# Normalisation ahead of a wait, and a rebuilt last stage with merged output, in a two-layer graph network on one core

### What does this kernel compute?

```python
def _sage(x, adj, Wr, Wx, b, mf):
    deg = jnp.clip(jnp.sum(adj, axis=-1, keepdims=True), 1.0, None)
    agg = jnp.einsum('bij,bjd->bid', adj, x) / deg
    out = agg @ Wr + x @ Wx + b
    nrm = jnp.maximum(jnp.linalg.norm(out, axis=-1, keepdims=True), NORM_EPS)
    return out / nrm * mf[..., None]
...
h = jnp.maximum(_layernorm(x, axis=-1), 0.0)
adj_d = _dilate(adj, mask)
h1 = _bn(relu(_sage(h,  adj_d, mf, Wr1, Wx1, b1)), g1, be1)
h2 = _bn(relu(_sage(h1, adj_d, mf, Wr2, Wx2, b2)), g2, be2)
h3 = _bn(relu(_sage(h2, adj_d, mf, Wr3, Wx3, b3)), g3, be3)
out = x + (concatenate([h1, h2, h3]) * mf @ Wl + bl) * mf
```

### Which lines change?

1. In the third stage, ScalarE normalises the input of graph p+1 before it waits for the second half of the aggregation, not after.
2. The rank term of the last stage, two float32 matmuls with 9 rows, becomes two float32r matmuls with 26 rows: `rho` and the fixed rows are each split into a high and a low part, and the products and the bias are laid out as rows. `setup` builds two small selection tables for it, and the last stage starts with more small VectorE operations.
3. In the last stage's loop ScalarE takes the square root before it copies the transposes, and VectorE takes the moments after the scales.
4. The jump products of the last three graphs are computed after the loop, one of them from a third buffer, and are left in PSUM, where their product with h3 is accumulated onto them.
5. The output part is merged into the last stage, with the three late graphs first. For three of the 16 graphs ScalarE scales the product and GpSimd adds it; VectorE does the other 13. The last graph is stored in two halves.

```diff
 FIRST = 10
+RANKS = 3 * NK + 2
...
+        C["sel"], C["own"] = sb("sel", [RANKS, NK]), sb("own", [RANKS, 2])
...
+            e.wait_ge(S["ident"], 1)
+            rest, diag = P.sb("rest", [RANKS, 1]), C["ident"][0:RANKS]
+            e.tensor_reduce(rest[:], diag[:, 3 * NK:RANKS], AXX, ALU.add).then_inc(S["sums"], 1)
+            e.tensor_reduce(C["sel"][:], diag[:, 0:3 * NK].rearrange("p (r k) -> p k r", k=NK), AXX, ALU.add).then_inc(
+                S["sums"], 1)
+            e.tensor_reduce(C["own"][:, 0:1], diag[:, 0:2 * NK], AXX, ALU.add)
+            e.tensor_reduce(C["own"][:, 1:2], diag[:, 2 * NK:3 * NK], AXX, ALU.add)
+            e.wait_ge(S["sums"], 2)
+            e.tensor_scalar(C["sel"][:], C["sel"][:], rest[:, 0:1], None, ALU.add).then_inc(S["sel"], 1)
...
                     elif j == 0:
                         e.wait_ge(E[f"a1st{m}"], 16 * G // 2)
-                    e.wait_ge(F["ag"], 2 * m + j + 1)
                     if j == 1 and p + 1 < G:
                         norm(p + 1)
+                    e.wait_ge(F["ag"], 2 * m + j + 1)
                     e.activation(a1[m % 2][:, half(j)], acc[j][:], ACT.Copy).then_inc(F["ev"], 1)
 
...
-def layer1_third(nc, A, C, S):
+def layer1_last(nc, A, C, S):
     with ExitStack() as ctx:
         P = Scope(nc, ctx, "c3", C["bank"][1])
-        E = P.sems("zi0 zi1 zi2 ai0 ai1 ai2 yi0 yi1 xi0 xi1 nz ny tz zt bs pr1 pr2 py c f sq cl nrm rn rm zr"
-                   " pb tb px out kbias krow ones tr rho")
+        E = P.sems("zi0 zi1 zi2 ai0 ai1 ai2 yi0 yi1 yi2 xi0 xi1 nz ny tz zt bs pr1 pr2 py c f sq cl nrm rn rm zr"
+                   " pb tb px out vh vl vb split krow tr rho jump h fin add sc addp store")
         zT, part = C["z3"], [p.rearrange("p (k d) -> p k d", d=128) for p in C["part"]]
         o = [P.sb(f"o{i}", [128, NK, 128]) for i in range(2)]
         z = [P.sb(f"z{i}", [128, NK, 128]) for i in range(2)]
         tb = P.sb("tb", [128, NK, 128])
         spare = [C["stage"][:, 2 * i:2 * i + 2, :].rearrange("p a b -> p (a b)") for i in range(2)]
-        yi = [spare[0], flat2(C["xt"])]
+        yi = [spare[0], flat2(C["xt"]), C["z3"][G - 1]]
         zi = [spare[1]] + [P.sb(f"zi{i}", [128, N])[:] for i in (1, 2)]
         ai = [flat2(C["h0"])] + [P.sb(f"ai{i}", [128, N])[:] for i in (1, 2)]
-        rhoT = [P.sb(f"rhoT{i}", [NK + 1, 128]) for i in range(2)]
-        krow = P.sb("krow", [NK + 1, NK, 128])
+        rhoT = [P.sb(f"rhoT{i}", [RANKS, 128], F32R) for i in range(2)]
+        rho3 = P.sb("rho3", [128, G, RANKS], F32R)
+        krow = P.sb("krow", [RANKS, NK, 128], F32R)
+        bh, ph = (o[1][0:RANKS, i, :].bitcast(F32R) for i in range(2))
+        bl, pl, mix = (o[1][0:RANKS, i, :] for i in range(2, 5))
         ss, s2, s3, rn, rm = (P.sb(n, [128, NK]) for n in ("rnss", "rns2", "rns3", "rnrn", "rm"))
         stats = P.sb("stats", [128, 2 * G, 6])
         p1, p2, py, pt = (P.ps(n, [128, NK, 128]) for n in ("p1", "p2", "py", "pt"))
-        fold3, fold_pe, fold_act, fold_dve = fold(P, C, stats, 3, None)
+        fold3, _, fold_act, fold_dve = fold(P, C, stats, 3, None)
+        LATE = G - 3
+        FINAL = [LATE, LATE + 1, LATE + 2] + list(range(LATE))
+        BANKS = [py, p2, p1, pt]
+        SCALED = (3, 7, 11)
+
+        def y_slot(n):
+            return 2 if n == LATE else n % 2
+
+        def y_count(n):
+            return 1 if n == LATE else n // 2 + 1 - (n % 2 == LATE % 2 and n > LATE)
+
+        def added(i):
+            return sum(k not in SCALED for k in range(i + 1)), sum(k in SCALED for k in range(i + 1))
 
         def sp(e):
             for n in range(G):
-                s, i = n % 3, n % 2
+                s = n % 3
                 if n == 2:
                     clear(e, C["bank"][0])
                 if n > 2:
                     e.wait_ge(E["py"], n - 2)
                 e.dma_start(zi[s], S["z2"][n]).then_inc(E[f"zi{s}"], 16)
                 e.dma_start(ai[s], S["ag2"][n]).then_inc(E[f"ai{s}"], 16)
-                if n > 1:
-                    e.wait_ge(E["py"], n - 1)
-                e.dma_start(yi[i], S["z1"][n]).then_inc(E[f"yi{i}"], 16)
+                if n > 1 and n != LATE:
+                    e.wait_ge(E["py"], n - 1 if n < LATE + 2 else LATE - 1)
+                e.dma_start(yi[y_slot(n)], S["z1"][n]).then_inc(E[f"yi{y_slot(n)}"], 16)
                 if n > 1:
                     e.wait_ge(E["px"], n - 1)
-                e.dma_start(C["part"][n], S["x1"][n]).then_inc(E[f"xi{i}"], 16)
+                e.dma_start(C["part"][n], S["x1"][n]).then_inc(E[f"xi{n % 2}"], 16)
+            for i, g in enumerate(FINAL):
+                by_dve, by_pool = added(i)
+                if i in SCALED:
+                    e.wait_ge(E["addp"], by_pool)
+                elif i < G - 1:
+                    e.wait_ge(E["add"], by_dve)
+                if i < G - 1:
+                    e.dma_start(A["out"][g], C["part"][g]).then_inc(E["store"], 16)
+                else:
+                    for j in range(2):
+                        e.wait_ge(E["add"], by_dve + j)
+                        e.dma_start(A["out"][g][:, half(j)], C["part"][g][:, half(j)]).then_inc(E["store"], 16)
+            e.wait_ge(E["store"], 16 * (G + 1))
 
         def pe(e):
             def turn(m):
                 e.wait_ge(E["zr"], m + 1)
                 e.wait_ge(E["rho"], min(m + 3, G))
+                if m:
+                    e.wait_ge(E["zt"], m)
                 for k in range(NK):
                     t = e.transpose(pt[:, k, :], z[m % 2][:, k, :], C["ident"][:])
                 t.then_inc(E["tz"], 1)
@@ -1745,7 +1786,18 @@
                     e.wait_ge(E["zt"], n - 2)
                 elif n:
                     e.wait_ge(E["rho"], n)
-                e.transpose(pt[0:NK, 0, :], C["rho"][:, n, :], C["ident"][:]).then_inc(E["tr"], 1)
+                else:
+                    e.wait_ge(E["split"], 4)
+                e.transpose(pt[0:RANKS, 0, :], rho3[:, n, :].bitcast(F32), C["ident"][:]).then_inc(E["tr"], 1)
+
+            def jump(n, to, done):
+                e.wait_ge(E["ny"], n + 1)
+                for k in range(NK):
+                    e.matmul(to[:, k, :], yi[y_slot(n)][:, blk(k)], C["W"][:, 9, :], start=(k % 4 == 0), stop=False,
+                             skip_group_check=True)
+                    t = e.matmul(to[:, k, :], zi[n % 3][:, blk(k)], C["W"][:, 10, :], start=False, stop=(n < LATE),
+                                 skip_group_check=True)
+                t.then_inc(E[done], 1)
 
             turn_rho(0)
             for n in range(G):
@@ -1771,31 +1823,45 @@
                 t.then_inc(E["pr1"], 1)
                 if n + 1 < G:
                     turn_rho(n + 1)
-                e.wait_ge(E["ny"], n + 1)
-                if n:
-                    e.wait_ge(E["out"], n)
-                for k in range(NK):
-                    e.matmul(py[:, k, :], yi[n % 2][:, blk(k)], C["W"][:, 9, :], start=True, stop=False,
-                             skip_group_check=True)
-                    t = e.matmul(py[:, k, :], zi[s][:, blk(k)], C["W"][:, 10, :], start=False, stop=True,
-                                 skip_group_check=True)
-                t.then_inc(E["py"], 1)
+                if n < LATE:
+                    if n:
+                        e.wait_ge(E["out"], n)
+                    jump(n, py, "py")
                 if n:
                     turn(n - 1)
+            e.wait_ge(E["out"], LATE)
+            jump(LATE, py, "jump")
+            e.wait_ge(E["c"], G)
+            jump(LATE + 1, p2, "jump")
             turn(G - 1)
+            e.wait_ge(E["f"], 8 * G)
+            jump(LATE + 2, p1, "jump")
+            for i, g in enumerate(FINAL):
+                to = BANKS[i % 4]
+                e.wait_ge(E["h"], i + 1)
+                if i == 3:
+                    e.wait_ge(E["zt"], G)
+                elif i > 3 and i - 4 in SCALED:
+                    e.wait_ge(E["sc"], added(i - 4)[1])
+                elif i > 3:
+                    e.wait_ge(E["add"], added(i - 4)[0])
+                for k in range(NK):
+                    t = e.matmul(to[:, k, :], zT[g][:, blk(k)], C["W"][:, 11, :], start=(i > 2), stop=True,
+                                 skip_group_check=True)
+                t.then_inc(E["fin"], 1)
 
         def act(e):
             def turn(m):
                 e.wait_ge(E["tz"], m + 1)
+                if m == G - 1:
+                    e.wait_ge(E["jump"], 1)
                 e.activation(zT[m], flat2(pt), ACT.Copy).then_inc(E["zt"], 1)
 
             def rho(n):
                 e.wait_ge(E["tr"], n + 1)
-                if n == 0:
-                    e.wait_ge(E["ones"], 1)
                 if n > 1:
                     e.wait_ge(E["pr2"], n - 1)
-                e.activation(rhoT[n % 2][0:NK, :], pt[0:NK, 0, :], ACT.Copy).then_inc(E["rho"], 1)
+                e.activation(rhoT[n % 2][:], pt[0:RANKS, 0, :], ACT.Copy).then_inc(E["rho"], 1)
 
             rho(0)
```

(139 more changed lines are left out.)

### Where does the old version spend its time?

The page is one execution under the profiler, slowest core; times in us unless marked ns, Lnnn a source line. Parts: engine busy times, 40 slices in busy tenths (PEclk is TensorE's granted clock), DMA queues, the critical chain, the costliest instruction groups (busy, mean ns, idle before and its releaser), DMA issues. The chain is left out here.

```text
span 2764.1 us, 41213 instructions
## 1 busy us (share of the span) xinstructions
PE 2661.3 (96%) x13446; PEld 1681.8 (61%) x13446; DVE 2182.7 (79%) x5589; ACT 1272.7 (46%) x3780; POOL 1070.0 (39%) x486
## 2 busy tenths in 40 slices
PE   6999999999999999999999989999999999998997
PEld 4666666666666666666666654555555555555886
DVE  5889999999888998999999868666666445654667
ACT  3555645665454454656554312333333344443664
POOL 4635344300143455740000005766666414342661
PEclk9999999999999999999999999999999999999998
DMA  6466365462283384572161123555555359995553
GB/s 239 149 214 193 106 211 161 123 210 77 63 268 122 106 280 154 156 234 86 55 198 66 30 67 142 197 197 199 197 198 198 115 208 371 374 371 209 214 199 123
DMA packets 321647, 489.17 MB, mean 177 GB/s; under 512 B 20496, under 2 KB 214416, under 8 KB 321424
## 3 DMA queue, kind: packets, MB, share of 16 engines
q1 hardware_dynamic: 321424, 486.43, 51.4%
HBM read 419.24 MB, written 67.11 MB: 176 GB/s over the span
## 5 line engine op out<-in xcount | busy, mean ns | idle before, releaser
L599 POOL TENSOR_SCALAR a_T<-stage 128x512 uint8<-128x512 f32 x256 | 515.1, 2021 | 698.9 <-DMA stage<-in_adjT 696.4
L679 PE MATMUL a_acc<-a_ew,a_Hr 128*128 128x512 f32 x1536 | 758.9, 602 | 0.0
L860 DVE TENSOR_TENSOR a_ew<-adj,a_cos 128x512 f32<-128x512 f32 x768 | 506.7, 681 | 37.2 <-PE a_cos L672 36.2
L670 PE MATMUL a_cos<-a_nh 128*128 128x512 f32 x768 | 407.9, 531 | 3.8 <-DVE a_nl L852 2.9
L1683 POOL TENSOR_TENSOR b_dsum<-adj 128x1024 f32<-128x1024 f32 x15 | 133.3, 8887 | 608.7 <-DVE adj L1591 608.7
L679 PEld LDWEIGHTS a_acc<-a_ew,a_Hr 128*128 128x128 f32 x1536 | 268.4, 190 | 139.7 <-issue 104.9
L785 ACT ACTIVATE a_vr<-a_D,a_small 128x128 f16<-128x128 f32 x560 | 210.1, 457 | 252.6 <-DVE a_small L930 252.4
L795 ACT ACTIVATE a_v<-a_D,a_wb,a_small 128x256 f16<-128x256 f32 x512 | 260.3, 561 | 116.3 <-PE a_D L713 105.4
L672 PE MATMUL a_cos<-a_nh,a_nl 128*128 128x512 f32 x768 | 304.2, 396 | 0.0
L671 PE MATMUL a_cos<-a_nl,a_nh 128*128 128x512 f32 x768 | 302.0, 393 | 0.0
L1346 PE MATMUL b_acc<-adj,b_z 128*128 128x512 f32 x512 | 225.0, 592 | 0.0
(11 more groups left out here) (237 smaller groups left out, 4605.2 us busy)
## 6 DMA issues: line engine op xcount, KB each, us to landing
adj<-in_adjT SPq DMA_DIRECT2D x108, 1024.0 KB, 12.8
adj<-in_adjT SPq DMA_DIRECT2D x128, 512.0 KB, 4.3
stage<-in_adjT SPq DMA_DIRECT2D x256, 256.0 KB, 3.2
stage<-in_adj SPq DMA_DIRECT2D x256, 256.0 KB, 3.7
scr_keep<-a_kp SPq DMA_DIRECT2D x256, 64.0 KB, 1.5
scr_z<-b_zT SPq DMA_DIRECT2D x32, 512.0 KB, 3.0
scr_ag<-b_a SPq DMA_DIRECT2D x32, 512.0 KB, 3.2
stage<-scr_keep SPq DMA_DIRECT2D x13, 1024.0 KB, 7.7
```

What stands on the lines that cost most here:

```text
L599: e.tensor_scalar(TT[:, Q * (quad % 2) + i, 4 * h:4 * h + 4, blk(k)].bitcast(U8), ats[h], 0.0, ONE8, ALU.is_gt, ALU.mult).then_inc(T["at"], 1)
L670: e.matmul(cos[j][:], n[:, blk(k)], n[:, half(j)], start=True, stop=False)
L679: e.matmul(acc[j][:], Hr[u % 2][:, k, :], ew[idx % EW][:], start=(k == 0), stop=(k == NK - 1)).then_inc(E["agg"], 1)
L860: e.tensor_tensor(ew[idx % EW][:], adj[g % 2][:, k, half(j)], cos[j][:], ALU.mult).then_inc(E["ew"], 1)
```

### What were the times without the change?

| quantity | value |
|---|---|
| time before, median of 3 | 2768.86 us (2766.58 to 2771.67) |
| time of the profiled execution | 2765.86 us |
| span of its trace | 2764.1 us |
| TensorE busy / VectorE / ScalarE / GpSimd | 2661.3 / 2182.7 / 1272.7 / 1070.0 us |
| third stage, one graph | 19.8 us |
| last stage, its loop, one graph | 10.23 us |
| output part, from its first normalisation to the end | 2721.97 to 2764.1 us |
| output part, TensorE busy | 31.6 us (256 matmuls) |

### What happened to the run time?

Change in run time: -1.8%.

| | before | changed |
|---|---|---|
| time, median of 4 | 2769.51 us (2766.58 to 2771.67) | 2721.68 us (2714.66 to 2723.40) |
| ratio, 95% interval | | 0.9823 (0.9804 to 0.9843) |
| span of the profiled execution | 2764.1 us | 2719.7 us |

The change is faster by 47.8 us in the medians, 1.8 per cent, and by 44.4 us in the two traces. The traces say where; each interval is a difference of two starts in them.

What follows compares the result with a forecast made beforehand. TensorE was taken to bound both places where the change acts. Gains of 18.6 + 12 + 8 + 0.5 + 7 = 46 us, of which 43 were taken for slips in the new orders, gave 2726 us, range 2714 to 2742.

Steps and rivals of the forecast that it cites:

- The third stage: Third stage: normalisation moved ahead of the wait falls into ScalarE idle time; 14 graphs give back 1.33 us each, 18.6 us.
- The doubt: Third stage: DMA, busy 0.99 at 374 GB/s, might hold the stage at its old 19.8 us; no separate chance given.
- the lag that was expected to fit into the slack: Third stage: DMA lag under 1 us a graph should fit, as adjacency loads land a whole aggregation early.
- The loop of the last stage: Last stage's loop: float32r rank term, 1.98 to about 0.5 us; turn from 10.23 to about 9.25; twelve graphs give 12 us.
- the preparation was not hidden: Last stage: longer preparation of the rank rows, some 2 us, was to hide behind loads and a cold TensorE.
- the output addition would hold back the next jump product: Last stage's loop: next jump product waits for the output addition, ending 4.6 us after rank term starts; turn about 9.25.
- The last three graphs: Last stage's loop: without jump products, the last three graphs become bound by ScalarE at 8.2 us; gain 8 us.
- the hand-over to the output: Between last stage's loop and output part: joining the stages drops 0.5 us of hand-over.
- the forecast's sum for ScalarE: Last three graphs of the last stage: sum of ScalarE's rows, 8.2 us, taken as their bound.
- The output part: Output part: VectorE's 16 times 2.16 us becomes TensorE's 16 times 1.8 (28.8 us), last store half as large; 7 us.
- a TensorE kept warm by the late products: End of the last stage: late jump products fit into waits for relu and fold, and warm TensorE; no separate size.

### Why was the prediction right, and where its terms were off?

The time fell from 2769.5 to 2721.7 us (ratio 0.9823, 0.9804 to 0.9843); 2726 us was forecast, with 2714 to 2742 as the range. Two causes make most of it. The normalisation moved ahead of its wait gives 22.4 us: moved alone, it shortened the third stage from 327.9 to 305.6 us, and the whole change has 305.6. The shorter rank term gives some 12 us in the last stage: with the float32 form put back alone, the loop returned from 9.20 to 10.23 us a graph and the way from the first rank term to the output part grew by 14.1 us, of which the simpler preparation gives 1.7 back. The rest of the 44.4 us between the traces is 5.4 us in the stretch of the last three graphs and 4.5 us in the output part.

**The third stage: right in mechanism, 4 us too small.** The forecast was 14 gaps of 1.33 us in TensorE, 18.6 us. The stage's turn went from 19.78 to 18.18 us: 1.60 us, 14 times, which makes the 22.4 us. The idle time that the profile showed was only a part of each gap. From the start of the 32 aggregation matmuls to the start of the next projection it took 15.23 us and now takes 13.73, so the gap was 1.50 us by starts: the last matmul's modelled end lies 0.17 us behind the next start where nothing waits (2431.76 + 13.90 against 2445.49). And the projection itself took 1.89 us to the start of its successor behind a gap, and 1.79 us without. The rows of the two stages, of before and then of the changed kernel:

```profile
2389.50 13.90 PE L1443 MATMUL b_acc<-adj,b_z 128*128 128x512 f32 x32
2404.73 2.05 PE L1407 MATMUL b_p<-W,xt 128*128 128x128 f32 x16 [1.33 <-ACT xt L1533]
2406.62 1.04 PE L1457 MATMUL b_pt<-ident,b_z 128*128 128x128 f32 x8
```

```profile
2427.31 1.95 PE L1417 MATMUL b_p<-W,b_x 128*128 128x128 f32 x16
2429.10 1.04 PE L1467 MATMUL b_pt<-ident,b_z 128*128 128x128 f32 x8
...
2431.76 13.90 PE L1453 MATMUL b_acc<-adj,b_z 128*128 128x512 f32 x32
...
2445.49 0.72 PE L1417 MATMUL b_p<-W,xt 128*128 128x128 f32 x5
```
 
The doubt was whether the DMA, busy 0.99 of the time at 374 GB/s, would keep up. It did: without the gaps it moved 402 to 403 GB/s. The Trainium skill, "HBM Reference", Specifications (TRN2), puts a core that streams alone at about 425 GB/s, bounded by its DMA engines; the traces agree as far as they go, with slices of up to 414 GB/s in the kernel before. GpSimd's last products for the last graph were done 12.1 us before that graph's aggregation began, now 8.3 us: the lag that was expected to fit into the slack took 4 us of it.

**The loop of the last stage: right in mechanism and size.** Forecast were 9.25 us a graph and 12 us in all; measured 9.20 us, and 12.6 us after 1.7 us more preparation. Two details differ. The rank term costs 0.66 us from its start to the projection behind it, not 0.5. And the preparation was not hidden: the first rank term came 1.7 us later after the stage's first load; but it was returned, since the term took 1.18 instead of 3.75 us at the cold start. That the output addition would hold back the next jump product was right, but by 0.24 us a graph only; the rest of the 9.20 us is almost all TensorE's own work. The new orders of ScalarE and VectorE are needed for it: with the old ones alone put back that wait grew to 0.57 us, the loop took 9.53 us, and the output part began 5.0 us later.

**The last three graphs: the step that failed.** The forecast was that without their jump products these graphs are bound by ScalarE at 8.2 us each, which was to give 8 us, and the hand-over to the output 0.5 us. Three turns of 8.2 instead of 10.23 us make only 6.1 us; the other 2 had no source. From the rank term of graph 13 to the output part it went from 42.7 to 37.3 us, 5.4 us. The turns came out as forecast: 6.01 and 8.19 us to the rank terms of graphs 14 and 15, 6.3 us less than before. But from the last rank term to the output part it took 23.1 us, where it had been 22.2. TensorE ran ahead, and ScalarE's work on the last graph did not follow it: against the run with all jump products back in the loop its rank term came 4.3 us sooner after the stage's first load (140.2 against 144.5), its relu only 1.6 us (153.1 against 154.7). The hand-over gave 0.3 us (the first normalisation is preceded by 0.81 us of idle time, not 1.09).

Beside the new orders of ScalarE and VectorE, one relief of TensorE was enough to shorten this stretch; the second gave nothing more. With the jump products back in the loop and the short rank term kept, it took 36.8 us; with the float32 rank term back and the late products kept, 36.9 us; with both reliefs, 37.3 us in the profiled execution of the changed kernel and 35.8 us in an execution of a kernel that has the same code up to the output part. So single executions don't settle differences under about 1.5 us here. With both reliefs and the old orders it took 38.9 us; no run has the new orders without a relief, so what they give alone stays open.

Two things look like costs of the late products, and neither has a measured size. First, the first of them stood on TensorE in front of the last transposes, which came 2.2 us after their relu. In the other execution of the same code they came 0.5 us after it, because the granted clock was back at 1.00 for that product, and with the product moved ahead of the transposes of graph 14 the way from the last rank term to the output part was 21.9 us, against 23.1 and 21.5 us in those two. So the move shows no gain. Second, ScalarE waited for small VectorE instructions that took longer than alone; the forecast's sum for ScalarE names no such wait. In the changed kernel's timeline the scales of graph 14, the last but one, take 1.91 us, and end when GpSimd's addition ends; the small instruction in front of the square root takes 1.05 us, and ends at 2661.82, where GpSimd's product ends at 2661.79:

```profile
2659.89 1.90 POOL L1993 TENSOR_TENSOR c_tb<-rows,mf 128x1024 f32<-128x1024 f32 x1
...
2660.77 1.05 DVE L1950 TENSOR_SCALAR c_rns<-c_rnss 128x8 f32<-128x8 f32 x1 [0.77 <-ACT c_z L1877]
...
2661.87 2.35 POOL L1997 TENSOR_TENSOR adj<-adj,c_tb 128x1024 f32<-128x1024 f32 x1
...
2662.33 1.91 DVE L1956 TENSOR_TENSOR c_rm<-c_rnrn,mf 128x8 f32<-128x8 f32 x1
...
2664.28 2.44 ACT L1885 ACTIVATE c_z<-c_o,c_rm 128x128 f32<-128x128 f32 x8 [1.30 <-DVE c_rm L1956]
```

ScalarE stood 1.30 us in front of relu there, and 1.11 us in front of the square root, where 0.24 us is the rest without a neighbour: some 2.2 us in this graph, and 0.8 in the one before; in the last graph the scales took 0.17 us and nothing was lost. No run took GpSimd's work out of the way, so whether these waits are paid in full is not shown.

**The output part: right in direction, 2.5 us too large.** Forecast were 7 us, with a TensorE kept warm by the late products: TensorE's 16 times 1.8 us in place of VectorE's 16 times 2.16, and a last store half as large. Measured were 4.5. The store gave 0.3 us (from the last addition to the end 2.8 us, before 3.1). And 1.8 us a graph held only at full clock: the first three graphs took 7.1 us, with a granted clock of 0.69 in the first, 1.7 us more than three times 1.8. Where the same output part started at a clock of 1.00, in the run with the first late jump product moved ahead of the transposes of graph 14, it took 36.0 us, 6.1 less than before; in four executions it took 36.0 to 38.1 us, and the output part of before 42.1 and 41.0 us in two. With all 16 additions on VectorE and as warm a start it took 39.0 us, so the three graphs given to ScalarE and GpSimd are worth some 3 us.

The errors had opposite signs: 3.8 us too little in the third stage, 5.6 us too much in the last three graphs and the output part. That the total came so near to the sum of the terms (46 us, of which 43 were forecast; 44.4 between the traces, 47.8 in the medians) is partly luck. The part ahead of the third stage, where the kernels hardly differ, varied by up to 9.5 us between executions, all of it within layer 0; what makes it vary stays open.

### What carries over to other kernels?

Before a long wait of an in-order engine, look for work that needs nothing of it and that another engine will need right after; it is worth the gap in the other engine by its starts, and the slower restart behind it, which together were 1.60 us where the profile showed 1.33 us idle. A busy share of 0.99 of the DMA queues is not yet a limit: compare the GB/s with the best slices of the same stage, and see how long before their use the data are ready. Two reliefs of the same engine don't add up once another engine sets the pace: here either one, with the new orders, took the stretch of the last three graphs from 42.7 to about 37 us, and both together took it no further. Before a single execution is read, look for a second execution of the same code in another run: here two of them differed by 1.5 us in that stretch, more than the effect that was sought.

### What did the runs show of the hardware?

Small VectorE instructions of 8 columns waited for whole GpSimd instructions. The scales (two inputs in SBUF) took at least 0.17 us, at the median 0.65 and at most 1.91 us in the changed kernel; the median was 0.17 us before, when their place in the loop was another. Columns: duration in ns, least, median, most.

```profile
L1956 DVE TENSOR_TENSOR c_rm<-c_rnrn,mf x16: 166/653/1909, 2534.7 to 2671.3; 128x8 f32<-128x8 f32 x16
```

```profile
L1854 DVE TENSOR_TENSOR c_rm<-c_rnrn,mf x16: 167/168/1723, 2556.5 to 2712.5; 128x8 f32<-128x8 f32 x16
```

The Trainium skill, "SBUF — State Buffer", Who interferes with whom, says that a VectorE instruction with two SBUF inputs contends with a GpSimd instruction that reads SBUF, and calls the port pair that they share an exclusive lock. The traces agree: the 1.91 us instruction above ends at 2664.24 us, GpSimd's, which began first, at 2664.22.

TensorE at the granted clock of 0.50 (1.2 GHz, against 2.4 GHz at 1.00) took 1.97 us for eight transposes instead of 1.04, after 2.84 us of idling, in the kernel with the first late jump product moved ahead of the transposes of graph 14. The clock differs between executions of the same code: the first graph of the output part took 2.88 us with a granted clock of 0.69 in one, and 2.05 us at 1.00 in another, with the same 2.30 us of idling before it. The first late jump product took 4.9 us in the first and 3.6 us in the second.
